# Gated mixture-of-experts and attention: routed sums and gating product kept in PSUM, small steps of the second norm moved to VectorE

### What is the reference?

```python
xn = layernorm(x)
# attention branch, with its own norm and a residual
z = layernorm(xn) * gamma + beta
s = softmax(causal(q @ k.T) / 16) @ v @ o_proj + xn          # q, k, v = z @ qkv
# expert branch
w, idx = top_k(softmax(xn @ gate_w.T), 6); w = w / sum(w)
routed = sum over the 6 of  w_k * (silu(xn @ w1[idx_k].T) @ w2[idx_k].T)
g, u   = split(xn @ shared_gate_up.T)
shared = (silu(g) * u) @ shared_down.T
out = x + s * silu(routed + shared)
```

### What was edited?

The routed sum of batch b is held in PSUM, in bank 2 or 7 (`sums[b % 2]`) instead of in `ffn`; the shared expert's product is written by TensorE straight into that bank, and `add_shared` adds `extra` to it in place, ahead of the weighted rows. Only batch 7's finished sum goes to an SBUF tile. The gating product `gated` is held in bank 6. The factors of 0.5 are taken out of the weights and put into the tanh and the last step. In the second norm, GpSimd does only the power, two experts later; VectorE adds epsilon and forms the shift. ScalarE's first `z` rows are made one loop turn earlier, and `vo` is computed in bank 1 or 5.

```diff
@@ buffers
-        ffn = room(1, 2 * H).rearrange("p (s d) -> p s d", s=2)
-        gated = room(1, 2 * H)
+        sums = [bank[2], bank[7]]
+        last_sum = room(1, 2 * H)
+        gated = bank[6]
@@ GpSimd, expert loop
-                        if e == E - 8:
-                            rstd2_of()
+                        if e == E - 6:
+                            pool.wait_ge(var2_ready, 1)
+                            pool.tensor_tensor(rstd2[:], var_eps[:], minus_half[:], ALU.pow).then_inc(rstd2_ready, 1)
@@ ScalarE, expert loop
-                    repeat(act, r, E // 4 - 2, two)
-                    act.wait_ge(gb_in, 16)
+                    repeat(act, r, E // 4 - 3, two)
                     act.wait_ge(shift2_ready, 1)
                     z_of(0)
+                    two(E // 4 - 3)
+                    act.wait_ge(gb_in, 16)
                     z_evac(0, bank[0])
@@ VectorE, expert loop
-                    ins.then_inc(var2_ready, 1)
-                    with dve.Fori(NT * 3 // 4, NT - 2) as t:
-                        four(t)
+                    ins.then_inc(bn2_step, 1)
+                    dve.wait_ge(bn2_step, 1)
+                    dve.tensor_scalar(var_eps[:], mean_var2[:, :, 1], EPS, None, ALU.add).then_inc(var2_ready, 1)
+                    four(NT - 4)
+                    dve.wait_ge(rstd2_ready, 1)
+                    dve.scalar_tensor_tensor(out=shift2[:], in0=mean_var2[:, :, 0], scalar=-1.0, in1=rstd2[:],
+                                             op0=ALU.mult, op1=ALU.mult).then_inc(shift2_ready, 1)
+                    four(NT - 3)
@@ VectorE, batches: add_shared
                     dve.wait_ge(down_done, b + 2)
-                    dve.wait_ge(routed_step, (2 * K - 1) * b + FIRST[b])
-                    dve.scalar_tensor_tensor(out=ffn.rearrange("p s d -> p (s d)"), in0=bank[7][:], scalar=0.5,
-                                             in1=ffn.rearrange("p s d -> p (s d)"),
-                                             op0=ALU.mult, op1=ALU.add).then_inc(down_read, 1)
+                    dve.tensor_tensor(sums[b % 2][:], sums[b % 2][:], extra[:, 2 * b:2 * b + 2, :].rearrange("p s d -> p (s d)"),
+                                      ALU.add).then_inc(down_read, 1)
@@ VectorE, batches: order in batch(b)
+                if b:
+                    add_shared(b)
                 combine(b, range(0, FIRST[b]))
                 attended(b)
-                add_shared(b)
                 combine(b, range(FIRST[b], 2 * K))
@@ TensorE
-                pe.wait_ge(pv_read, b)
+                pe.wait_ge(out_ready, 2 * b)
                 pe.matmul(bank[6][:, 0:H], probs_t[:, 0:P], vo[:, 0, :], start=True, stop=True)
@@
                     repeat(pe, r, last - 1, two)
+                    pe.wait_ge(xg_t_ready[0], end - 2)
                     transpose_z(0, bank[0])
@@
                 attend(b)
                 if shared:
-                    shared_down(b + 1, bank[7])
+                    if b >= 2:
+                        pe.wait_ge(final_step, 2 * (b - 1))
+                    shared_down(b + 1, sums[b % 2])
                     vo_of(b + 1)
```

More of the change, by code:

```diff
@@ L252, in gated_moe_attention @@
         gathers_begun, stores_begun, hot_a_begun = sem("gathers_begun"), sem("stores_begun"), sem("hot_a_begun")
-        stats2_step, var2_ready, rstd2_step, shift2_ready = (sem(n) for n in ("stats2_step", "var2_ready", "rstd2_step", "shift2_ready"))
+        stats2_step, bn2_step, var2_ready, rstd2_ready, shift2_ready = (
+            sem(n) for n in ("stats2_step", "bn2_step", "var2_ready", "rstd2_ready", "shift2_ready"))
         yg_first, yg_rest = ([sem(f"{n}{i}") for i in range(RING)] for n in ("yg_first", "yg_rest"))
@@ L496, in again @@
                 experts(r)
[L498 to L505, removed]
             def gather_y(b, s, k, landed, pairs=E // 2):
@@ L609, in _ @@
             act.wait_ge(down_done, 1)
-            act.activation(extra[:, 0:2, :].rearrange("p s d -> p (s d)"), bank[1][:], ACT.Copy, scale=0.5).then_inc(down_read, 1)
+            act.copy(extra[:, 0:2, :].rearrange("p s d -> p (s d)"), bank[1][:]).then_inc(down_read, 1)
             for m in range(SC):
@@ L633, in g_evac, with vo_evac @@
                 act.copy(g_t[:].rearrange("p c s -> p (c s)"), src[:]).then_inc(gt_ready, 1)
-            def vo_evac(b, src=bank[2]):
+            def vo_evac(b, src=bank[1]):
                 act.wait_ge(vo_done, b + 1)
@@ L691, in ffn_tanh @@
                 act.wait_ge(combined, b + 1)
-                act.activation(ffn_th, ffn.rearrange("p s d -> p (s d)"), ACT.Tanh, scale=0.5).then_inc(ffn_th_ready, 1)
+                act.activation(ffn_th, sums[b % 2][:], ACT.Tanh, scale=0.25).then_inc(ffn_th_ready, 1)
             def last_tanh(s):
                 act.wait_ge(combined, NB + s)
-                act.activation(ffn_th[:, s * H:(s + 1) * H], ffn[:, s, :], ACT.Tanh, scale=0.5).then_inc(ffn_th_ready, 1)
+                act.activation(ffn_th[:, s * H:(s + 1) * H], last_sum[:, s * H:(s + 1) * H], ACT.Tanh, scale=0.25).then_inc(ffn_th_ready, 1)
             def batch(b):
@@ L721, in batch @@
                 if not last:
-                    vo_evac(b + 1)
+                    vo_evac(b + 1, bank[1 if shared else 5])
                     ffn_tanh(b)
@@ L895, in finish @@
                 dve.wait_ge(fin_step, n + 5)
-                dve.tensor_scalar(row(weight)[:, 0:K], f_wk[:, 0:K], f_inv[:, 0:1], 0.5, ALU.mult, ALU.mult).then_inc(fin_step, 1)
+                dve.tensor_scalar(row(weight)[:, 0:K], f_wk[:, 0:K], f_inv[:, 0:1], None, ALU.mult).then_inc(fin_step, 1)
             def place_slots(r):
@@ L922, in experts @@
                     dve.wait_ge(down_done, 2)
-                    dve.tensor_scalar(extra[:, NT - 2:NT, :].rearrange("p s d -> p (s d)"), bank[5][:], 0.5, None, ALU.mult).then_inc(down_read, 1)
+                    dve.tensor_copy(extra[:, NT - 2:NT, :].rearrange("p s d -> p (s d)"), bank[5][:]).then_inc(down_read, 1)
                 def four(t, finishing=()):
@@ L1006, in softmax_head @@
                 dve.tensor_scalar(row_bias[:], row_max[:], -SCALE, None, ALU.mult).then_inc(bias_ready, 1)
-            def ffn_free(b):
-                dve.wait_ge(ffn_th_ready, b)
-                dve.wait_ge(final_step, 2 * b)
             def add_shared(b):
@@ L1016, in add_shared @@
                     dve.wait_ge(down_done, b + 2)
-                    dve.wait_ge(routed_step, (2 * K - 1) * b + FIRST[b])
-                    dve.scalar_tensor_tensor(out=ffn.rearrange("p s d -> p (s d)"), in0=bank[7][:], scalar=0.5,
-                                             in1=ffn.rearrange("p s d -> p (s d)"),
-                                             op0=ALU.mult, op1=ALU.add).then_inc(down_read, 1)
+                    dve.tensor_tensor(sums[b % 2][:], sums[b % 2][:], extra[:, 2 * b:2 * b + 2, :].rearrange("p s d -> p (s d)"),
+                                      ALU.add).then_inc(down_read, 1)
             def add_row(b, s, k, step):
-                dve.scalar_tensor_tensor(out=ffn[:, s, :], in0=ring[b % RING][:, s, k, :], scalar=weight[:, 2 * b + s, k:k + 1],
-                                         in1=extra[:, 2 * b + s, :] if k == 0 else ffn[:, s, :],
+                total = sums[b % 2][:, s * H:(s + 1) * H]
+                done = last_sum[:, s * H:(s + 1) * H] if b == NB - 1 and k == K - 1 else total
+                dve.scalar_tensor_tensor(out=done, in0=ring[b % RING][:, s, k, :], scalar=weight[:, 2 * b + s, k:k + 1],
+                                         in1=extra[:, 2 * b + s, :] if k == 0 and in_extra(b) else total,
                                          op0=ALU.mult, op1=ALU.add).then_inc(step, 1)
@@ L1032, in combine @@
                     if q == 0:
-                        ffn_free(b)
+                        if not in_extra(b):
+                            dve.wait_ge(down_read, b + 2)
                         dve.wait_ge(yg_first[b % RING], 16 * so_far(FIRST, b))
                     if q == FIRST[b]:
-                        if not in_extra(b):
-                            dve.wait_ge(down_read, b + 2)
                         dve.wait_ge(yg_rest[b % RING], 16 * so_far(REST, b))
@@ L1072, in final @@
             def final(b, n, cols, read):
-                att_part, ffn_part = att[:, cols], ffn.rearrange("p s d -> p (s d)")[:, cols]
+                att_part, ffn_part = att[:, cols], (last_sum if b == NB - 1 else sums[b % 2])[:, cols]
                 x_part = x_all[:, 2 * b:2 * b + 2, :].rearrange("p s d -> p (s d)")[:, cols]
@@ L1077, in final @@
                 dve.wait_ge(pv_read, b + 1)
+                if b < NB - 1:
+                    dve.wait_ge(ffn_th_ready, n + 1)
                 dve.tensor_tensor(gated[:, cols], ffn_part, att_part, ALU.mult).then_inc(final_step, 1)
@@ L1085, in final @@
                     dve.wait_ge(out_stored[b % 2], 16 * 2 * (b // 2))
```

(18 more changed lines are left out.)

### Where does the old version spend its time?

The page is one execution under the profiler, slowest core; times in us unless marked ns, Lnnn a source line. Parts: engine busy times, 40 slices in busy tenths (PEclk is TensorE's granted clock), DMA queues, the critical chain, the costliest instruction groups (busy, mean ns, idle before and its releaser), DMA issues.

```text
span 423.3 us, 7652 instructions
## 1 busy us (share of the span) xinstructions
PE 370.4 (87%) x2129; PEld 291.1 (69%) x2129; DVE 280.8 (66%) x926; ACT 155.8 (37%) x309; POOL 245.3 (58%) x281
## 2 busy tenths in 40 slices
PE   0995767999999999999999997898699999999940
PEld 0885646777777777777777765676487788888820
DVE  4689992278888888884354542234447878878795
ACT  2677652233333333333333332432133533533320
POOL 4442406775565655655556467307677777777771
PEclk9996998999999999999999999999589999999995
DMA  7652002479878788888887857764434344434442
GB/s 272 234 165 71 2 1 77 136 237 301 264 254 285 256 279 264 257 295 250 277 265 252 300 187 234 252 202 134 146 99 125 104 120 124 117 101 125 121 124 63
DMA packets 44666, 78.02 MB, mean 184 GB/s; under 512 B 6784, under 2 KB 33120, under 8 KB 44640
## 3 DMA queue, kind: packets, MB, share of 16 engines
q1 hardware_dynamic: 33184, 47.23, 33.6%
q0 software_dynamic: 10752, 29.37, 23.9%
q10 hardware_dynamic: 704, 1.12, 0.7%
HBM read 56.72 MB, written 20.97 MB: 184 GB/s over the span
## 4 chain that ended last, share of the span: by engine, by line
PE 50%; POOL 23%; issue 12%; DVE 8%; DMA 4%; ACT 1%; POOLq 0%; DVEq 0%; ACTq 0%; SPq 0%
PE bank L1283 13%; POOL space_a L508 13%; PE bank L1304 12%; POOL space_b L508 8%; PE bank L1290 7%; PE bank L1312 7%; PE bank L1271 6%; PE bank L1167 2%; DMA space_a<-xn_rows,slot_token 2%; DVE space_b L808 1%; DVE space_a L810 1%; POOL space_a L454 1%; DMA x_all<-in_x_rows 1%; PE bank L1158 1%; DMA y_rows<-space_a 1%
## 5 line engine op out<-in xcount | busy, mean ns | idle before, releaser
L454 POOL DMA_INDIRECT space_a<-xn_rows,slot_token x128 | 122.3, 955 | 89.6 <-issue 48.5
L856 DVE SCALAR_TENSOR_TENSOR space_a<-space_a,bank 128x512 f32<-128x512 f32 x64 | 41.1, 684 | 75.1 <-ACT space_a L651 74.8
L508 POOL DMA_INDIRECT space_a<-y_rows,y_row x60 | 60.7, 1011 | 18.3 <-issue 18.3
L1304 PE MATMUL bank<-w_sb,space_a 128*128 128x256 f32 x256 | 60.5, 379 | 0.0
L651 ACT ACTIVATE space_a<-bank 128x512 f32<-128x512 f32 x64 | 34.7, 594 | 66.7 <-PE bank L1290 66.7
L508 POOL DMA_INDIRECT space_b<-y_rows,y_row x36 | 37.5, 1042 | 28.9 <-DMA y_rows<-space_a 18.9
L1304 PEld LDWEIGHTS bank<-w_sb,space_a 128*128 128x128 f32 x256 | 46.3, 190 | 5.2
L1188 PE MATMUL bank<-xn_t,up_sb 128*128 128x256 f32 (+1 forms) x192 | 44.7, 382 | 1.6 <-DVE hs L767 1.6
L863 DVE COPY space_a<-bank 128x512 f32<-128x512 f32 x64 | 41.0, 683 | 5.3 <-PE bank L1312 5.3
L1188 PEld LDWEIGHTS bank<-xn_t,up_sb 128*128 128x128 f32 (+1 forms) x192 | 34.0, 181 | 8.5 <-DVE hs L767 2.7
L1271 PE MATMUL bank<-ident,space_a 128*128 128x128 f32 x256 | 34.2, 276 | 5.3 <-DMA space_a<-xn_rows,slot_token 5.3
(11 more groups left out here) (150 smaller groups left out, 580.2 us busy)
## 6 DMA issues: line engine op xcount, KB each, us to landing
y_rows<-space_a SPq DMA_DIRECT2D x32, 512.0 KB
w_sb<-in_w_t SPq DMA_DIRECT2D x32, 352.0 KB, 3.4
w_sb<-in_w_main SPq DMA_DIRECT2D x32, 256.0 KB
w2r_sb<-in_w_rest SPq DMA_DIRECT2D x64, 48.0 KB
x_all<-in_x_rows SPq DMA_DIRECT2D x4, 512.0 KB, 8.7
xn_rows<-xn_all SPq DMA_DIRECT2D x4, 512.0 KB, 3.1
space_a<-xn_rows,slot_token POOLq DMA_INDIRECT x128
out_rows<-space_b SPq DMA_DIRECT2D x16, 128.0 KB, 2.3
```

The lines of the kernel that those rows point to most:

```text
L454: pool.indirect_dma_start(xg[c][i][:, h, :], None, xn_rows, bass.IndirectOffsetOnAxis(ap=index(h), axis=0)).then_inc(xg_in[c][i], 16)
L508: pool.indirect_dma_start(ring[b % RING][:, s, k, :], None, y_rows[0:pairs * 2 * SLOTS, :], bass.IndirectOffsetOnAxis(ap=y_row[:, 2 * b + ...
L856: dve.scalar_tensor_tensor(out=hid[c][i][:], in0=th[i][:], scalar=1.0, in1=up_bank[c][i][:], op0=ALU.add, op1=ALU.mult).then_inc(hid_ready ...
L1304: pe.matmul(bank[4 + i][:, h * H:(h + 1) * H], hid[c][i][:, h * P:(h + 1) * P], w2_sb[c][:, i, :], start=h == 0, stop=False, skip_group_ch ...
```

### How fast was the old version?

| what | value |
|---|---|
| time, median of 3 runs | 424.66 us (423.0 to 424.75) |
| the profiled execution | 425.08 us, span 423.3 us |
| busy: PE, DVE, ACT, POOL | 370.4, 280.8, 155.8, 245.3 us |
| chain that ended last, whole span | PE 50%, POOL 23%, issue 12%, DVE 8% |
| start of the softmax's first step (DVE L1001), batches 1 to 7 | 315.29, 330.82, 345.53, 360.31, 375.08, 389.87, 404.64 us |
| issue of the last gather (POOL L508) ends; its data lands | 413.4 us; 416.75 us |
| end of DVE's last instruction | 419.24 us |
| PE idle between the experts and batch 0 | 295.16 to 298.14 us |
| granted PE clock, 294 to 296, 298 to 310, 312 to 354 us | 1.00, 0.50, 1.00 |

### What did the forecast say?

VectorE was taken to set the pace in the batches, so its waits inside a batch count. 424.7 + 19 - 4 - 1 + 1 = 440 us, given as 439 us, range 432 to 449 us.

### Faster or slower?

The kernel now needs 4.5% more time.

The changed kernel takes 443.68 us (median of 4 runs, 443.33 to 444.11) against 424.71 us beside it (4 runs): ratio 1.0451, 95% interval 1.0415 to 1.0487. It is 19.0 us slower. The profiled execution has a span of 442.2 us against 423.3 us.

A forecast was written before the change was run, and what follows sets the result against it.

The forecast's parts named there:

- The order: VectorE, batches 1 to 6: 3.25 us of work moves behind the shared product's wait; about 3.3 us longer each, batch 1 2.6.
- The size: Whole kernel: waits in batches 1 to 6 cost 19 us; likeliest time 439 us, against 424.7 us before.
- a risk that would take the time past 450 us: TensorE idles some 2 us per batch; if its clock fell to 0.50 in every batch, time would pass 450 us.
- the likeliest case: Whole kernel: 439 us, range 432 to 449 us; chance of slower 0.94.
- Batch 0: First batch after the experts: the forecast's sum holds no term for it.
- The expert phase: Experts: TensorE's waits of 2.01, some 0.8 and 1.08 us near GpSimd's norm and z rows shrink; about 4 us off.
- GpSimd and the end: Batch 7: gathers may get back to 0.95 us, GpSimd no longer last; data waits of about 1 us disappear.
- the rival that GpSimd would set the end: Unhindered gathers, about 1 us less a batch, and shorter experts set the end: about 415 us; chance of faster 0.04.
- the 1 us set aside for PSUM operands: VectorE's steps with operands in PSUM: a cost of no more than 1 us in all.
- 19 - 4 - 1 + 1: Terms added to 424.7 us: batch waits 19, experts -4, batch 7's data waits -1, PSUM operands +1; 440 us.

### Why was the prediction right in its direction and size, and what it missed?

**The order: right, and the main cause.** The prediction said that the change puts VectorE's wait for the shared expert's product of the same batch ahead of all twelve weighted rows, while TensorE needs 4.2 us from the last hidden rows to that product, in which 3.25 us of rows and the attention read used to lie. That is what happened: VectorE's idle stretch ahead of the sum with that product went from 0.89 us to 4.25 us in a batch at the full clock, and such a batch lasted 3.1 us longer (3.3 us forecast), batch 1 2.4 us (2.6 us forecast). The old kernel with only this order took 448.63 us, 5.65% more than before; the changed kernel with the old order took 420.4 us, 1.0% less than before. So the new order is the main cause of the 19.0 us that the kernel lost: it costs 23 to 24 us (443.68 against 420.4 us, and 448.63 against 424.73 us), of which the rest of the change gave some back. It moved no work onto another engine and added none; it took away what VectorE did while TensorE worked, in a loop in which each waits for the other. Order and PSUM sums are tied as the change was written, since TensorE starts its product in the bank that then holds the sum, and all rows are added to it there. The Trainium skill, PSUM — Partial Sum Buffer, Specifications (TRN2), states that a VectorE instruction may take at most one tensor input from PSUM, so rows summed early in PSUM could not be added to a product in PSUM in one step. No run here shows it; the kernel that kept the old order summed its early rows in SBUF.

**The size: nearly right, with the clock left out of the sum.** The prediction put 19 us on batches 1 to 6; they took 22.8 us more (2.37 + 20.39). The waits alone, taken from the batches at the full clock, are 18.0 us in all. The other 4.7 us are three batches of 19.3 to 19.6 us instead of 17.9 us. In them the granted clock fell to 0.50 after TensorE had waited 2.3 us for VectorE. The prediction named this, as a risk that would take the time past 450 us if it came in every batch, and put nothing for it in the likeliest case. It came in three of the five gaps of 2.3 us, at 1.4 to 1.7 us each; by an estimate from these turns five falls would have made about 447 us, so the risk was priced too high as well. The kernel whose gap was filled with 12 matmuls that nobody reads shows the cause: its clock was 1.00 and batches 2 to 6 took 18.0 to 18.1 us each. It took 439.44 us, though in its trace 2.4 us of the gain lie ahead of batch 0, where the matmuls do nothing. By the Trainium skill, TensorE: Matmul & The Clock Gate, HAM oscillation, a kernel whose TensorE waits again and again between short bursts of work can fall to the half rate and come back each time. The trace agrees in kind, with 0.50 at 356 to 358 us and 1.00 again at 360 us; it also shows equal gaps with and without a fall.

**Batch 0: missed.** The prediction let batch 0 stand as it was. It lasted 2.72 us longer. The step that failed is the reading of the new waits: moving the attention product `vo` to the bank that another attention product, `g`, is copied from put a wait for ScalarE's copy of `g` ahead of it, also in batch 0, where `vo` uses another bank. ScalarE makes the next `z` tiles first, so TensorE stood for 2.12 us, and the low clock, which had ended with `vo` before, lasted into the attention products, two of which took 1.06 us instead of 0.59 us. With that wait taken out, batch 0 took 14.02 us instead of 16.85 us and the kernel 440.16 us.

**The expert phase: right.** About 4 us were forecast for GpSimd's shorter pause and the earlier `z` rows. Batch 0's softmax began 3.98 us earlier, after a first product of 2.93 us in both executions, and TensorE's waits of 2.01, 0.79 and 1.08 us near the end of the experts were gone. The old kernel with only the norm's part of the change took 419.3 us, 1.4% less than before.

**GpSimd and the end: right in kind, too small.** Gathers that took 1.2 to 1.3 us beside VectorE's steps in SBUF went back to 945 ns, and this shortened no batch up to 6, as GpSimd was no longer last: its last gather ended 25.6 us before batch 7's first row. So the rival that GpSimd would set the end, at about 415 us, did not come. The time from batch 7's softmax to the end became 2.60 us shorter where 1 us was forecast. VectorE's waits for gathered data there, 0.42 and 0.60 us, are gone, and its part is 0.73 us shorter; the other 1.87 us lie behind its last instruction, with only the last store left (4.06 us before, 2.19 us after). That stretch took 3.9 us in the kernel with the norm's part alone, which also gathered until late, and 2.1 to 2.2 us in all the others; what makes it longer isn't shown. Of the 1 us set aside for PSUM operands nothing is seen: 483 ns a row instead of 480 ns.

The terms with their measured sizes, in place of 19 - 4 - 1 + 1: 18.0 us for the order's waits, 4.7 us for the clock behind them, 2.7 us for batch 0, less 4.0 us in the experts and 2.6 us at the end. Before rounding they sum to 18.9 us, the difference of the two profiled spans.

### What carries over to other kernels?

Where two engines hand work back and forth, look for what the first does between its last input to the second and the second's answer; a wait moved ahead of that work costs all of it, once in each turn, here 3.1 us of 14.8 us. Terms that VectorE adds in place to an accumulator started by TensorE must all wait for it, so keep early terms in a place of their own and add them in when the product has come. When buffers change places, write down the new owner of each and every wait this brings, in the first and last turn also; and ask what a new idle stretch on TensorE does to its clock.

### What did the runs show of the hardware that was not expected?

Idle stretches of 2.3 us on TensorE were followed by a granted clock of 0.50 in three of five batches and not in the others, with the same work before and after them: in the changed kernel a turn was 19.27, 19.58 or 19.57 us with the fall (batches 2, 3 and 5) and 17.90 or 17.89 us without. In two further kernels with such gaps, the old one with the new order and the changed one without batch 0's wait, it was three of five again, in batches 2, 3 and 5 and in batches 2, 4 and 6. With such a gap filled by matmuls whose result nobody reads the long turns were gone.

GpSimd's gathers become longer beside VectorE instructions that have two tensor inputs in SBUF. In the kernel before, VectorE's three such steps at L1078 to L1086 lie from 349.12 to 351.39 us, and the gathers of that time are these:

```profile
348.05 0.95 POOL L508 DMA_INDIRECT space_b<-y_rows,y_row  x1 [0.31 <-issue]
349.30 1.32 POOL L508 DMA_INDIRECT space_b<-y_rows,y_row  x1 [0.30 <-issue]
350.92 1.29 POOL L508 DMA_INDIRECT space_a<-y_rows,y_row  x1 [0.30 <-issue]
352.51 0.95 POOL L508 DMA_INDIRECT space_a<-y_rows,y_row  x1 [0.31 <-issue]
```

In the changed kernel, with one input of nearly every such step in PSUM, the mean was 945 ns over all 96; with the early rows summed in SBUF again it was 954 and 950 ns. The Trainium skill, SBUF — State Buffer, Who interferes with whom, states that a VectorE instruction with two SBUF inputs contends with a GpSimd instruction that reads SBUF, as the second input comes through an interface that both share. If a gather counts as such an instruction, which no run here shows, the trace agrees, with 1.29 to 1.32 us instead of 0.95 us beside such steps, though not every gather beside them is longer.
